# Summing both parts of each interaction by one VectorE addition, in a quantum-style recommendation tower on one Trainium2 core

## The chip, the cores and the metric

The kernel runs on one core of a Trainium2 chip. Time is device microseconds of one execution; the figure for a kernel is the median of its runs. Engines: TensorE (PE, matmuls; PEld are its weight loads), VectorE (DVE), ScalarE (ACT), GpSimd (POOL) and SyncE (SP), which here issues the DMAs. SBUF is the working memory, PSUM the memory that matmuls write (8 banks of 512 fp32 per partition).

## The reference, cut to what matters

Two encoders and an attention give, for each of 1024 rows and 4 slots n, complex vectors (attn_r, attn_i) of 512 elements. The part that the change touches comes next:

```
R = einsum('bnd,ned->bne', attn_r, int_Wr) - einsum('bnd,ned->bne', attn_i, int_Wi)
I = einsum('bnd,ned->bne', attn_r, int_Wi) + einsum('bnd,ned->bne', attn_i, int_Wr)
phase = arctan2(Ii * Rj - Ri * Ij, Ri * Rj + Ii * Ij)      # for each pair of slots i, j
f = cos(phase) * strength[..., None]
sup_r = einsum('bijd,bjd->bd', f, R)
sup_i = einsum('bijd,bjd->bd', f, I)
norm = sqrt(sum(sup_r ** 2 + sup_i ** 2, -1) + 1e-08)      # sup_r, sup_i are divided by it
```

Then come two measurement matrices, an amplitude, a layer norm with gelu, and three dense layers to one number per row.

## The kernel before

Rows lie on the 128 partitions. The encoders and the attention fill the first 2400 us; the stage from 2408 us on is the one that matters here. It goes over T = 8 tiles of 128 rows, and in each over N = 4 slots; a turn is one slot of one tile, counted g = 4t + n.

The complex interaction is made of three real products instead of four (weights prepared as planes): a first product F, and two others A and B, so that R = A + F and I = B + F. On TensorE, `interfere(t, n)` (L1846) writes F to bank 4 + n%2 (L1868), A to bank b = 2(n%2) and B to bank b + 1 (L1877), each by four matmuls of 128x512 in fp32, which the chip runs as two instructions each. So there are 24 matmul instructions in a turn, and two more for L1881: an identity matrix times the copy of F in SBUF (`kept`), accumulated onto bank b + 1. That makes I in PSUM. After a tile's four turns, `turn_sup` (L1883) transposes the superposition of two tiles before.

ScalarE, in the order written out in its `sup_tile` (L897): `keep_z` (L818) copies F from PSUM to `kept` (L824). `evac_z` (L826) copies I to `z_t` (L833), squares it from PSUM (L837), and, when VectorE has made R, squares that (L839). `root` (L841) makes an inverse square root of the magnitude by Ln and Exp (L845 to L852), with two table loads. `first_weights` (L880) makes eight products with `strength` for a half of the columns. `norm_root`, `norm_scale`, `norm_squares` and `evac_sup` belong to the superposition of two tiles before.

VectorE, in its `sup_tile` (L1547), per slot n: `magnitudes` (L1379; L1385 adds the squares), then a quarter of `superpose` for the tile before (`cosines` in slots 0 and 2, `g_sums` and `z_sums` in slots 1 and 3, among them L1422 to L1481), then `real_part` for the next slot (L1374; L1377: R = A + F into `z_t`), then `inverse` (L1391, L1393; it waits for `root`) and `phasors` (L1397).

GpSimd adds two planes of a finished superposition per tile (L1140) behind ScalarE's `evac_sup`. SP loads the weight planes into a ring of five and the attention tiles into two buffers; each load waits until the product that used the buffer is done (`z_first`, `z_part`).

TensorE's products A and B of turn g wait until the banks of turn g - 2 have been read: for `z_real` (VectorE has read bank b) and `sq_done` (ScalarE has read bank b + 1). F of turn g waits until the F of turn g - 2 has been kept. After the last tile, `measure` (L1913) goes on with the measurement products (L1939, L1910, L1956), whose first copies (`keep_first`, L944) stand on ScalarE behind the last `root`.

Of the kernel before, what the change touches and what calls it, by code (L numbers as in the profile page):

```python
# [20 lines left out]
ACT = mybir.ActivationFunctionType  # L21
ALU = mybir.AluOpType
AX = mybir.AxisListType

P = 128
# [9 lines left out]
D = 512  # L35
KD = D // P
N = 4
# [46 lines left out]
TILE_STEPS = 2 * HALF_STEPS  # L84
# [5 lines left out]
def build(nc, x_units, w_units, b1, cols, eye, mask_d, bv, ids, tbls, int_w, post_w, post_b, topz_w, top2_w,  # L90
          s_T, top_part, at_T, sup_d, int_c, y):
    with ExitStack() as ctx:
        def sb(name, shape, dt, where=ctx):
            return where.enter_context(nc.sbuf_tensor(name, shape, dt))

        def sem(name):
            return ctx.enter_context(nc.semaphore(name))

        ps = ctx.enter_context(nc.psum_tensor("ps", [P, 8, 512], F32))

        colt = sb("colt", [P, C_ALL], F32)
        ident = sb("ident", [P, P], F32)
# [65 lines left out]
        z_t = [sb(f"z_t{i}", [P, N, 2, D], F32, sup) for i in range(2)]  # L168
# [8 lines left out]
        sqr = sb("sqr", [P, 2, 2, D], F32, sup)  # L177
# [6 lines left out]
        kept = [sb(f"kept{i}", [P, D], F32, sup) for i in range(2)]  # L184
# [80 lines left out]
        z_kept = sem("z_kept")  # L265
        z_part = sem("z_part")
        at_in = [sem(f"at_in{i}") for i in range(2)]
        z_mm = sem("z_mm")
        z_evac = sem("z_evac")
        z_real = sem("z_real")  # L270
        sq_imag = sem("sq_imag")
        cur = sem("cur")
        sq_done = sem("sq_done")
        m_step = sem("m_step")
# [6 lines left out]
        sup_step = sem("sup_step")  # L281
# [301 lines left out]
        def _(act):  # L583
# [234 lines left out]
            def keep_z(t, n):  # L818
                act.wait_ge(z_first, t * N + n + 1)
                if not (isinstance(t, int) and t == 0 and n < 2):  # L820

                    act.wait_ge(z_mm, t * N + n - 1)
                    act.wait_ge(z_real, t * N + n - 1)
                act.activation(kept[n % 2][:, :], ps[:, 4 + n % 2, :], ACT.Identity).then_inc(z_kept, 1)  # L824

            def evac_z(t, par, n):  # L826
                bank = n % 2 * 2
                now = isinstance(t, int)
                act.wait_ge(z_mm, t * N + n + 1)
                if n == 0 and not (now and t < 2):  # L830

                    act.wait_ge(sup_step, t * TILE_STEPS - TILE_STEPS - 2)
                act.activation(z_t[par][:, n, 1, :], ps[:, bank + 1, :], ACT.Identity).then_inc(z_evac, 1)  # L833
                if not (now and t == 0 and n < 2):

                    act.wait_ge(rc_done, t * N + n - 1)
                act.activation(sqr[:, n % 2, 1, :], ps[:, bank + 1, :], ACT.Square).then_inc(sq_imag, 1)  # L837
                act.wait_ge(z_real, t * N + n + 1)
                act.activation(sqr[:, n % 2, 0, :], z_t[par][:, n, 0, :], ACT.Square).then_inc(sq_done, 1)  # L839

            def root(t, n, par):  # L841
                act.wait_ge(m_step, t * N + n + 1)
# [11 lines left out]
            def norm_squares(t, par):  # L854
                act.wait_ge(sup_step, t * TILE_STEPS + TILE_STEPS)
                if isinstance(t, int) and t == 0:
                    act.wait_ge(o_low, 16 * T)
                else:
                    act.wait_ge(nrm_sq, t)
                    act.wait_ge(st_evac, t * 2)  # L860
                act.activation(ps[:, 6:8, :], sup_t[par][:, :, :], ACT.Square, accum_out=norm[:, 0, par:par + 1]).then_inc(nrm_sq, 1)
# [35 lines left out]
            def sup_tile(t, par):  # L897

                now = isinstance(t, int)
                past = not now or t >= 2  # L900
                evac_z(t, par, 0)
                if past:
                    norm_squares(t - 2, par)
                keep_z(t, 1)
                root(t, 0, par)
                evac_z(t, par, 1)
                if not now or t >= 1:
                    first_weights(t - 1, 1 - par, 0)
                keep_z(t, 2)
                if past:  # L910
                    norm_root(t - 2, par)
                root(t, 1, par)
                evac_z(t, par, 2)
                keep_z(t, 3)
                if past:
                    norm_scale(t - 2, par)
                root(t, 2, par)
                evac_z(t, par, 3)
                if not now or t >= 1:
                    first_weights(t - 1, 1 - par, 1)  # L920
                if not (now and t == T - 1):
                    keep_z(t + 1, 0)
                if past:
                    evac_sup(t - 2, par)
                root(t, 3, par)
# [5 lines left out]
            with act.Fori(1, T // 2 - 1) as i:  # L931
                sup_tile(2 * i, 0)
                sup_tile(2 * i + 1, 1)
# [227 lines left out]
        def _(dve):  # L1161
# [209 lines left out]
            for t in range(1 + MATS, T):  # L1371
                value_tile(t, False)

            def real_part(t, par, n):  # L1374
                dve.wait_ge(z_part, (t * N + n) * 2 + 1)
                dve.wait_ge(z_kept, t * N + n + 1)
                dve.tensor_tensor(z_t[par][:, n, 0, :], ps[:, n % 2 * 2, :], kept[n % 2][:, :], ALU.add).then_inc(z_real, 1)  # L1377

            def magnitudes(t, par, n):  # L1379

# [166 lines left out]
            def sup_tile(t, par):  # L1547
                now = isinstance(t, int)
                past = not now or t >= 2
                for n in range(N):  # L1550
                    magnitudes(t, par, n)
                    if not (now and t == 0):
                        superpose(t - 1, 1 - par, n)
                    if n < 3:
                        real_part(t, par, n + 1)
                    elif not (now and t == T - 1):
                        real_part(t + 1, 1 - par, 0)
                    inverse(t, n)
                    if past and n == 0:
                        norm_eps(t - 2, par)  # L1560
                    if past and n == 1:
                        norm_rows(t - 2, par)
                    phasors(t, par, n)

            real_part(0, 0, 0)
            sup_tile(0, 0)
            sup_tile(1, 1)
            with dve.Fori(1, T // 2 - 1) as i:
# [62 lines left out]
        def _(pe):  # L1631
# [4 lines left out]
            for half in range(HALVES):  # L1636
                for e in range(2):
# [9 lines left out]
                    with pe.Fori(0, HC // 2) as hp:  # L1647
                        for par in range(2):
                            pe.wait_ge(h_evac, it(4 * HC) + hp * 8 + par * 4 + 4)
                            for j in range(8):  # L1650
# [4 lines left out]
                                for kk in range(2):  # L1655
                                    k = 2 * j + kk
                                    for bt in range(BT):
                                        if par == 0 and k == 0 and half + e:

                                            pe.wait_ge(s_evac, it(OC) + 1 - BT + bt + 1)  # L1660
                                        b = slice(bt * P, bt * P + P)
                                        w = slice(kk * 512, kk * 512 + 512)
                                        last = mm3(pe, ps[:, par * 4 + bt, :], x_hi[:, k, b], x_lo[:, k, b],
                                                   wh[:, w], wl[:, w], k == 0, k == KX - 1)
# [11 lines left out]
                    for j in range(U_TOP):  # L1676
# [7 lines left out]
                        for kk in range(2):  # L1684
                            k = e * 8 + 2 * j + kk
                            for c in range(4):
                                w = slice(kk * 512 + c * P, kk * 512 + c * P + P)
                                last = mm3(pe, ps[:, c, :], wh[:, w], wl[:, w], x_hi[:, k, :], x_lo[:, k, :],
                                           2 * j + kk == 0, 2 * j + kk == 7)
# [156 lines left out]
            def interfere(t, n):  # L1846
                g, b, a = N * t + n, n % 2 * 2, at_t[n % 2]

                def weights(p):
                    if n == 0:  # L1850
                        if t == 0:
                            pe.wait_ge(int_in[p], 16)
                        return fixed_w[p]
                    r = t * 9 + (n - 1) * 3 + p
                    pe.wait_ge(ring_in[r % RING], r // RING * 16 + 16)
                    return ring_w[r % RING]

                pe.wait_ge(at_in[n % 2], t * 32 + n // 2 * 16 + 16)
                if g == 0:
                    pe.wait_ge(wo_evac, 8 * T)  # L1860
                    pe.wait_ge(o_sum, KD * T)
                    pe.wait_ge(o_low, 16 * T)
                if g >= 2:

                    pe.wait_ge(z_kept, g - 1)
                w = weights(0)
                for k in range(KD):
                    last = pe.matmul(ps[:, 4 + n % 2, :], a[:, 2, k, :], w[:, k, :], start=(k == 0), stop=(k == KD - 1))  # L1868
                last.then_inc(z_first, 1)
                if g >= 2:  # L1870

                    pe.wait_ge(z_real, g - 1)
                    pe.wait_ge(sq_done, g - 1)
                for e in range(2):
                    w = weights(1 + e)
                    for k in range(KD):
                        last = pe.matmul(ps[:, b + e, :], a[:, 1 - e, k, :], w[:, k, :], start=(k == 0), stop=(e == 0 and k == KD - 1))  # L1877
                    last.then_inc(z_part, 1)

                pe.wait_ge(z_kept, g + 1)  # L1880
                pe.matmul(ps[:, b + 1, :], ident[:, :], kept[n % 2][:, :], start=False, stop=True).then_inc(z_mm, 1)  # L1881

            def turn_sup(t, par):  # L1883

# [242 lines left out]
```

## Time and profile before

| | us |
|---|---|
| median of 3 runs (2959.64 to 2962.56) | 2959.8 |
| the profiled execution | 2959.81 |
| its span | 2958.0 |
| TensorE busy, share of the span | 2913.3, 98% |
| VectorE | 1258.6, 43% |
| ScalarE | 1265.2, 43% |
| GpSimd | 993.0, 34% |

The span lies within the profiled execution; 1.8 us are around it. Busy times count an engine's instructions, not its waits. A matmul's end is modelled, so a busy TensorE is not one at its peak. The chain is the work that ended last, followed back at each step to what released it. In the rows below a time in square brackets is what the engine stood idle before the first instruction of the row, and the arrow names what ended that.

### The profile page before, as it was taken

The page shows a single profiled execution, that of the slowest core. Times are in us where ns is not written, and L with a number is a line of the kernel's source. Part 1 is how long each engine was busy: PE and PEld are TensorE (multiplying, and loading weights), DVE is VectorE, ACT ScalarE, POOL GpSimd, SP SyncE. Part 2 cuts the span into 40 slices and gives each one's busy share as a digit, 9 for nine tenths or more (in the row PEclk, how much of TensorE's full clock was granted, in tenths as well). Part 3 has the DMA queues.
Part 4 walks back from the last instruction along what each step waited for, and adds up shares of the span by engine and source line. Part 5 has one row for each costly group of instructions (what it writes and reads, how often), then busy time and mean ns, then how long its engine had stood idle before and what let it go on. Part 6 is the DMA issues. An engine that isn't in the chain of part 4 may idle for free.

```text
span 2958.0 us, 34918 instructions
## 1 busy us (share of the span) xinstructions
PE 2913.3 (98%) x12862; PEld 2240.0 (76%) x12862; DVE 1258.6 (43%) x1716; ACT 1265.2 (43%) x1661; POOL 993.0 (34%) x502
## 2 busy tenths in 40 slices
PE   9999999999999999999999999999999999999998
PEld 7887888878888788887888888878889864444453
DVE  3131000320012300114017888885455337999972
ACT  2132121232212312123238878873434347988732
POOL 4434444455444344444642112124333440000010
PEclk9999999999999999999999999999999999999999
DMA  5333333344333333333531101113464477878620
GB/s 180 99 100 121 118 116 99 101 146 146 117 101 102 114 118 121 101 102 109 176 121 41 46 28 37 48 64 115 166 218 142 142 260 271 303 277 303 225 79 0
DMA packets 179220, 389.83 MB, mean 132 GB/s; under 512 B 12721, under 2 KB 105649, under 8 KB 168498
## 3 DMA queue, kind: packets, MB, share of 16 engines
q1 hardware_dynamic: 138978, 362.08, 36.5%
q10 hardware_dynamic: 39120, 26.38, 2.9%
q8 instruction: 61, 1.00, 0.1%
q0 software_dynamic: 1024, 0.07, 0.1%
q14 instruction: 37, 0.30, 0.0%
HBM read 327.13 MB, written 61.35 MB: 131 GB/s over the span
## 4 chain that ended last, share of the span: by engine, by line
PE 84%; DVE 9%; ACT 4%; issue 3%; POOL 0%; DVEq 0%; ACTq 0%; POOLq 0%
PE ps L344 25%; PE ps L345 25%; PE ps L346 25%; PE ps L1804 2%; DVE pp L1422 2%; PE ps L1877 1%; PE ps L1996 1%; DVE hT_hi L1164 1%; PE ps L1910 1%; PE ps L1969 1%; DVE hT_lo L1166 1%; PE ps L1956 1%; DVE pp L1426 1%; PE ps L1868 1%; PE ps L1939 1%
## 5 line engine op out<-in xcount | busy, mean ns | idle before, releaser
L1047 POOL TENSOR_TENSOR w_lo<-raw,w_hi 128x1024 fp32r<-128x1024 f32 x272 | 655.0, 2408 | 834.5 <-ACT w_hi L605 721.7
L605 ACT ACTIVATE w_hi<-raw 128x1024 fp32r<-128x1024 f32 x224 | 237.5, 1060 | 928.6 <-PE ps L346 924.3
L344 PE MATMUL ps<-hT_hi,w_lo 128*128 128x512 f32 x1024 | 404.4, 395 | 9.2 <-DVE hT_lo L1166 5.3
L344 PE MATMUL ps<-w_hi,x_lo 128*128 128x512 f32 x1024 | 399.1, 390 | 2.7 <-POOL w_lo L1047 2.7
L346 PE MATMUL ps<-w_hi,x_hi 128*128 128x512 f32 x1024 | 399.0, 390 | 0.0
L345 PE MATMUL ps<-w_lo,x_hi 128*128 128x512 f32 x1024 | 398.9, 390 | 0.0
L346 PE MATMUL ps<-hT_hi,w_hi 128*128 128x512 f32 x1024 | 398.7, 389 | 0.0
L345 PE MATMUL ps<-hT_lo,w_hi 128*128 128x512 f32 x1024 | 398.5, 389 | 0.0
L1224 DVE TENSOR_SCALAR stage<-ps,colt 128x512 f32<-128x512 f32 x64 | 48.1, 751 | 607.3 <-PE ps L346 596.9
L1191 DVE TENSOR_TENSOR h<-ps,b1row 128x512 f32<-128x512 f32 x64 | 39.8, 684 | 618.3 <-PE ps L346 618.3
L344 PEld LDWEIGHTS ps<-hT_hi,w_lo 128*128 128x128 f32 x1024 | 192.3, 188 | 54.5 <-DVE hT_lo L1166 12.6
L344 PEld LDWEIGHTS ps<-w_hi,x_lo 128*128 128x128 f32 x1024 | 192.7, 188 | 44.4 <-POOL w_lo L1047 4.3
L345 PEld LDWEIGHTS ps<-w_lo,x_hi 128*128 128x128 f32 x1024 | 192.7, 188 | 40.1
L346 PEld LDWEIGHTS ps<-hT_hi,w_hi 128*128 128x128 f32 x1024 | 192.2, 188 | 40.2
L346 PEld LDWEIGHTS ps<-w_hi,x_hi 128*128 128x128 f32 x1024 | 192.5, 188 | 39.8
L345 PEld LDWEIGHTS ps<-hT_lo,w_hi 128*128 128x128 f32 x1024 | 192.5, 188 | 37.3
L1077 POOL TENSOR_TENSOR s_lo<-raw,s_hi 128x512 fp32r<-128x512 f32 x72 | 90.9, 1299 | 344.8 <-ACT s_hi L719 344.8
L344 PE MATMUL ps<-s_hi,x_lo 128*128 128x512 f32 x512 | 200.7, 392 | 0.9 <-DVEq L1227 0.9
L345 PE MATMUL ps<-s_lo,x_hi 128*128 128x512 f32 x512 | 200.8, 392 | 0.0
L346 PE MATMUL ps<-s_hi,x_hi 128*128 128x512 f32 x512 | 200.7, 392 | 0.0
L784 ACT ACTIVATE o_hi<-ps 64x512 fp32r<-64x512 f32 x128 | 75.9, 593 | 159.8 <-PE ps L1804 157.3
L689 ACT ACTIVATE w_hi<-raw 128x1024 fp32r<-128x1024 f32 x48 | 50.9, 1061 | 196.8 <-PE ps L346 196.8
(205 smaller groups left out, 5280.8 us busy)
## 6 DMA issues: line engine op xcount, KB each, us to landing
raw<-in_w_units SPq DMA_DIRECT2D x272, 512.0 KB, 3.5
int_b<-int_c SPq DMA_DIRECT2D x38, 1024.0 KB, 5.9
raw<-s_T SPq DMA_DIRECT2D x64, 512.0 KB, 4.1
at_t<-at_T SPq DMA_DIRECT2D x32, 768.0 KB, 6.9
int_b<-in_int_w SPq DMA_DIRECT2D x19, 1024.0 KB, 5.6
s_T<-stage ACTq DMA_DIRECT2D x64, 256.0 KB, 2.3
at_T<-out_st SPq DMA_DIRECT2D x64, 256.0 KB, 4.7
int_a<-int_c SPq DMA_DIRECT2D x14, 1024.0 KB, 6.3
```

Of the source, the lines that this page charges most:

```text
L344: pe.matmul(out, ll, rh, start=start, stop=False)
L345: pe.matmul(out, lh, rl, start=False, stop=False)
L346: return pe.matmul(out, lh, rh, start=False, stop=stop)
L605: act.activation(w_hi[u_slot(u, static)][:, :], raw[static % RAW][:, :], ACT.Identity).then_inc(hi_done, 1)
L689: act.activation(w_hi[u % SPLIT][:, :], raw[st % RAW][:, :], ACT.Identity).then_inc(hi_done, 1)
L784: act.activation(o_hi[HD * hh:HD * hh + HD, e, :, sub * P:sub * P + P], ps[HD * e:HD * e + HD, b:b + 2, :].rearrange("p k (c z q) -> p (k ...
L1047: pool.tensor_tensor(lo, raw[slot][:, :].rearrange("p (k b) -> p k b", k=2) if len(lo.shape) == 3 else raw[slot][:, :], hi.bitcast(F32), A ...
L1077: low = pool.tensor_tensor(s_lo[slot][:, e, kd, :].rearrange("p (s n b) -> p s n b", n=N, s=SUB), src, s_hi[slot][:, e, kd, :].bitcast(F32 ...
L1191: dve.tensor_tensor(h[:, bt, hc * 512:hc * 512 + 512], ps[:, (hc % 2) * 4 + bt, :], b1row[hc % 2][:, :], ALU.add).then_inc(h_evac, 1)
L1224: dve.tensor_scalar(stage[oc % 2][:, :], ps[:, oc % 4, :], col(e * C_ENC + C_B2 + oc), None, ALU.add).then_inc(s_evac, 1)
L1422: dve.tensor_tensor(pp[:, k:k + c, :, :], ph[par][:, i, :, x].unsqueeze(1).to_broadcast((P, c, 2, W_COLS)), ph[par][:, i + 1:N, :, x], ALU ...
L1804: last = pe.matmul(ps[:, 4 + sub % 2 * 2 + hd // 4, hd % 4 * P:hd % 4 * P + P], v_t[sub % 2][:, hd, :, :].rearrange("p e d -> p (e d)"), w ...
```

## The change

The identity product and ScalarE's copy of I go. TensorE ends the accumulation of B at its own four matmuls, as it does for A. VectorE's addition takes both banks at once: A and B (128 x 2 x 512 in PSUM) plus `kept`, broadcast over the two parts, into both parts of `z_t`. It waits for B (`z_part` at 2 per turn) where the old one waited for A. ScalarE squares both parts in one instruction of 128x1024 from `z_t`, where it had one of 512 from PSUM and one of 512 from SBUF. One semaphore, `z_sum`, takes the place of four: it frees TensorE's banks and `kept`, and releases the squares. ScalarE's wait on `sup_step` ahead of L833 goes, and so does its wait on `z_mm`. The order of the remaining work on every engine stays.

```diff
             def keep_z(t, n):
                 act.wait_ge(z_first, t * N + n + 1)
                 if not (isinstance(t, int) and t == 0 and n < 2):
-                    act.wait_ge(z_mm, t * N + n - 1)
-                    act.wait_ge(z_real, t * N + n - 1)
+                    act.wait_ge(z_sum, t * N + n - 1)
                 act.activation(kept[n % 2][:, :], ps[:, 4 + n % 2, :], ACT.Identity).then_inc(z_kept, 1)
-            def evac_z(t, par, n):
-                bank = n % 2 * 2
-                now = isinstance(t, int)
-                act.wait_ge(z_mm, t * N + n + 1)
-                if n == 0 and not (now and t < 2):
-                    act.wait_ge(sup_step, t * TILE_STEPS - TILE_STEPS - 2)
-                act.activation(z_t[par][:, n, 1, :], ps[:, bank + 1, :], ACT.Identity).then_inc(z_evac, 1)
-                if not (now and t == 0 and n < 2):
+            def squares(t, par, n):
+                act.wait_ge(z_sum, t * N + n + 1)
+                if not (isinstance(t, int) and t == 0 and n < 2):
                     act.wait_ge(rc_done, t * N + n - 1)
-                act.activation(sqr[:, n % 2, 1, :], ps[:, bank + 1, :], ACT.Square).then_inc(sq_imag, 1)
-                act.wait_ge(z_real, t * N + n + 1)
-                act.activation(sqr[:, n % 2, 0, :], z_t[par][:, n, 0, :], ACT.Square).then_inc(sq_done, 1)
+                act.activation(sqr[:, n % 2, :, :], z_t[par][:, n, :, :], ACT.Square).then_inc(sq_done, 1)
...
-            def real_part(t, par, n):
-                dve.wait_ge(z_part, (t * N + n) * 2 + 1)
+            def whole_z(t, par, n):
+                dve.wait_ge(z_part, (t * N + n) * 2 + 2)
                 dve.wait_ge(z_kept, t * N + n + 1)
-                dve.tensor_tensor(z_t[par][:, n, 0, :], ps[:, n % 2 * 2, :], kept[n % 2][:, :], ALU.add).then_inc(z_real, 1)
+                dve.tensor_tensor(z_t[par][:, n, :, :], ps[:, n % 2 * 2:n % 2 * 2 + 2, :],
+                                  kept[n % 2][:, :].unsqueeze(1).to_broadcast((P, 2, D)), ALU.add).then_inc(z_sum, 1)
...
                 last.then_inc(z_first, 1)
                 if g >= 2:
-                    pe.wait_ge(z_real, g - 1)
-                    pe.wait_ge(sq_done, g - 1)
+                    pe.wait_ge(z_sum, g - 1)
                 for e in range(2):
                     w = weights(1 + e)
                     for k in range(KD):
-                        last = pe.matmul(ps[:, b + e, :], a[:, 1 - e, k, :], w[:, k, :], start=(k == 0), stop=(e == 0 and k == KD - 1))
+                        last = pe.matmul(ps[:, b + e, :], a[:, 1 - e, k, :], w[:, k, :], start=(k == 0), stop=(k == KD - 1))
                     last.then_inc(z_part, 1)
-                pe.wait_ge(z_kept, g + 1)
-                pe.matmul(ps[:, b + 1, :], ident[:, :], kept[n % 2][:, :], start=False, stop=True).then_inc(z_mm, 1)
```

The callers change by name only: `squares` stands where `evac_z` stood, `whole_z` where `real_part` stood.

## Rows read from the trace of the kernel before

**Rows 1.** The page, busy time of the engines over the span.

```profile
PE 2913.3 (98%) x12862; PEld 2240.0 (76%) x12862; DVE 1258.6 (43%) x1716; ACT 1265.2 (43%) x1661; POOL 993.0 (34%) x502
```

**Rows 2.** Stretches: length, busy PE, PEld, DVE, ACT, POOL; clock, DMA share, GB/s.

```profile
2440.00:2480.00 40.00, 40.00 (x95) 17.72 (x94) 24.13 (x32) 28.69 (x44) 0.00 (x0) 1.00 0.75 274
2640.00:2680.00 40.00, 38.44 (x90) 16.57 (x89) 38.41 (x49) 35.99 (x59) 1.41 (x1) 1.00 0.76 265
```

**Rows 3.** The chain in order of time: start, length (us), work.

```profile
2412.30 6.87 PE ps L1877 x16
2419.17 0.86 PE ps L1881 x2
...
2474.96 0.87 PE ps L1881 x2
```

**Rows 4.** Timeline of TensorE: start, length, work, idle before it.

```profile
2621.97 1.12 PE L1881 MATMUL ps<-kept,ident 128*128 128x512 f32 x2 [0.20 <-ACT kept L824]
...
2764.85 1.12 PE L1881 MATMUL ps<-kept,ident 128*128 128x512 f32 x2 [1.23 <-ACT kept L824]
...
2795.39 5.40 PE L1910 MATMUL ps<-int_b,int_a 128*128 128x512 f32 x8 [3.59 <-ACT kept L944]
2800.62 3.60 PE L1956 MATMUL ps<-int_b,int_a 128*128 128x512 f32 x8
```

**Rows 5.** Timeline of VectorE, from turn 4 on.

```profile
2460.41 0.69 DVE L1377 TENSOR_TENSOR z_t<-ps,kept 128x512 f32<-128x512 f32 x1 [4.54 <-PE ps L1877]
2463.32 0.69 DVE L1391 SCALAR_TENSOR_TENSOR mm<-mm,sqr 128x512 f32<-128x512 f32 x1 [2.22 <-ACT sqr L852]
...
2466.33 0.69 DVE L1385 SCALAR_TENSOR_TENSOR mm<-sqr 128x512 f32<-128x512 f32 x1 [0.33 <-ACT sqr L839]
...
2475.02 0.68 DVE L1377 TENSOR_TENSOR z_t<-ps,kept 128x512 f32<-128x512 f32 x1
...
2481.04 1.23 DVE L1466 TENSOR_TENSOR g_t<-g_t,pp 128x1024 f32<-128x1024 f32 x1 [0.57 <-ACT pp L894]
```

**Rows 6.** Timeline of VectorE, from slot 1 of tile 4 on.

```profile
2616.53 0.68 DVE L1377 TENSOR_TENSOR z_t<-ps,kept 128x512 f32<-128x512 f32 x1
...
2618.57 1.22 DVE L1397 TENSOR_TENSOR ph<-z_t,mm 128x1024 f32<-128x1024 f32 x1
2619.71 0.68 DVE L1385 SCALAR_TENSOR_TENSOR mm<-sqr 128x512 f32<-128x512 f32 x1
...
2623.28 2.29 DVE L1473 TENSOR_TENSOR ph<-z_t,g_t 128x2048 f32<-128x2048 f32 x1
...
2629.19 0.69 DVE L1391 SCALAR_TENSOR_TENSOR mm<-mm,sqr 128x512 f32<-128x512 f32 x1 [0.94 <-ACT sqr L852]
...
2647.13 3.24 DVE L1473 TENSOR_TENSOR ph<-z_t,g_t 128x2048 f32<-128x2048 f32 x1
```

**Rows 7.** Waits from 2408 us on: who for whom, total us, times, longest.

```profile
DVE mm L1391 <- ACT sqr L852: 14.6, 10, 2.2
```

**Rows 8.** Line 1881: instructions, ns min/median/max, first and last start.

```profile
L1881 PE MATMUL ps<-kept,ident x64: 592/592/697, 2419.0 to 2776.5; 128*128 128x512 f32 x64
```

**Rows 9.** Timeline of ScalarE in tile 4.

```profile
2617.24 0.63 ACT L839 ACTIVATE sqr<-z_t 128x512 f32<-128x512 f32 x1 [2.70 <-DVE z_t L1377]
...
2623.45 1.28 ACT L845 ACT_TABLE_LOAD   x1
...
2628.54 0.61 ACT L852 ACTIVATE sqr<-sqr 128x512 f32<-128x512 f32 x1
2629.06 0.58 ACT L833 ACTIVATE z_t<-ps 128x512 f32<-128x512 f32 x1
...
2653.85 1.02 ACT L861 ACTIVATE ps<-sup_t 128x1024 f32<-128x1024 f32 x1
```

**Rows 10.** Timeline of VectorE in the last stage.

```profile
2817.97 0.75 DVE L1502 TENSOR_SCALAR sup_t<-sup_t,norm 128x1024 f32<-128x1024 f32 x1
```

**Rows 11.** Timeline of GpSimd in tile 4.

```profile
2646.82 1.41 POOL L1140 TENSOR_TENSOR st<-st 128x512 f32<-128x512 f32 x1 [46.20 <-ACT st L878]
```

More of the change, by code:

```diff
@@ L267, in build @@
         at_in = [sem(f"at_in{i}") for i in range(2)]
[L268 to L271, printed above, removed]
+        z_sum = sem("z_sum")
         cur = sem("cur")
@@ L900, in sup_tile @@
                 past = not now or t >= 2
-                evac_z(t, par, 0)
+                squares(t, par, 0)
                 if past:
@@ L905, in sup_tile @@
                 root(t, 0, par)
-                evac_z(t, par, 1)
+                squares(t, par, 1)
                 if not now or t >= 1:
@@ L912, in sup_tile @@
                 root(t, 1, par)
-                evac_z(t, par, 2)
+                squares(t, par, 2)
                 keep_z(t, 3)
@@ L917, in sup_tile @@
                 root(t, 2, par)
-                evac_z(t, par, 3)
+                squares(t, par, 3)
                 if not now or t >= 1:
@@ L1554, in sup_tile @@
                     if n < 3:
-                        real_part(t, par, n + 1)
+                        whole_z(t, par, n + 1)
                     elif not (now and t == T - 1):
-                        real_part(t + 1, 1 - par, 0)
+                        whole_z(t + 1, 1 - par, 0)
                     inverse(t, n)
@@ L1563, in sup_tile @@
                     phasors(t, par, n)
-            real_part(0, 0, 0)
+            whole_z(0, 0, 0)
             sup_tile(0, 0)
```

## The prediction

> **What bounds the kernel now.** The page's first part comes first: TensorE is busy 98% of the span, VectorE and ScalarE 43% [rows 1]. That is a mean over stages, and the change touches one stage only, the interactions and their superposition, from 2408.6 us on. So the second view is that of stretches: in 2440 to 2480 us TensorE is full (40.00 of 40) and VectorE busy for 24.13; in 2640 to 2680 both look full, 38.44 and 38.41 [rows 2]. Two full engines don't say which sets the pace; the chain does. To 2474.96 us it is matmuls without a break: per turn 6.87 us for the second and third product (L1877, 16 matmuls), 0.86 for the identity product (L1881), and for the first product (L1868), with eight such matmuls, half of L1877's, 3.43; the last of them stands at 2474.96 [rows 3], and after it no matmul is in the chain before 2795.39 [rows 4]. Between these it runs over VectorE, with one excursion to ScalarE per tile. VectorE's own times show the same: in tile 0 and up to turn 4 (g = 4t + n) it waits for the product, 4.54 us before L1377 at 2460.41, and for ScalarE behind it, 2.22 before L1391; after L1385 at 2466.33 one wait of 0.57 is left at 2481.04 [rows 5], and from tile 2 on one per tile before L1391 of slot 1, 0.94 us in the tile shown [rows 6]; the view of waits has ten before L1391, 14.6 us, four of them 2.22, so that six of 0.95 stay for tiles 2 to 7 [rows 7]. TensorE goes on back-to-back beyond 2475, to 2621.97, only because it had run ahead into its second pair of banks [rows 4].
>
> So there are two regimes: turns 0 to 4 go at TensorE's rate, the other 27 at VectorE's.
>
> The Trainium skill (Perfetto Trace Analysis, Identifying the Most-Contended Engine) takes occupancy as a fair measure for VectorE but not matmul busy time for TensorE. The trace agrees: of two engines at 96% of that stretch only VectorE lies in the chain.
>
> **The change part by part.**
>
> TensorE loses two instructions, 0.86 us together, in each of 32 turns (64 in all [rows 8]): 27.5 us of work. Only what lies in the first regime counts. Products of turn 0 end at 2419.17 [rows 3]; a turn now costs 3.43 + 6.87 = 10.30, so turn 4's last product ends at 2419.17 + 4 x 10.30 = 2460.37. VectorE now waits for this last product, where it waited for the second one; before, that came at 2460.4 as well, since four identity products (3.44) lay ahead of it and a third product of 3.43 behind it. So the new addition of turn 4 starts where the old one did. The gain comes behind it. Before, L1391 stood 2.22 us for the root of turn 3, which ScalarE had begun behind the evacuations [rows 5]. Now turn 3's products end at 2450.07; addition, L1391, L1393, L1397 and L1385 bring m to ScalarE some 4.4 us later, and a root takes 5.7 (2623.45 to 2629.15 [rows 9]): ended at 2460.2, before it is asked for. So the sequence runs as in the steady state, where L1377 to L1385 take 3.18 us (2616.53 to 2619.71 [rows 6]), plus the longer addition, 0.54 (below): 2460.41 + 3.72 = 2464.13 in place of 2466.33. VectorE's regime begins 2.2 us earlier.
>
> VectorE's L1377 goes from 128x512 to 128x1024. No row has an addition of 1024 with a PSUM input. Below: L1502 does 1024 in 0.75 us, though with one tensor input [rows 10]; above: two L1377 end to end, 2 x 0.68 = 1.37. The nearest is L1397, whose two inputs are as in the new line, one broadcast over both parts, but both in SBUF: 1.22 us [rows 6]. At 512 the PSUM addition (0.68) is as long as L1391 from SBUF (0.69), so I take 1.22, an increment of 0.54. Turns 5 to 31: 27 x 0.54 = + 14.6 us. TensorE is in time: turn 5's last product ends at 2470.7, VectorE comes to it at 2475.02 - 2.2 = 2472.8, and the margin grows by the difference of the rates. Without that cover the operations queued behind the addition on VectorE (L1391, L1393, L1397, L1385) would wait, and ScalarE's squares with them.
>
> ScalarE loses L833 and L837 (0.58 us each) and gets one Square of 1024 for L839. In slot 1 the two cost nothing: ScalarE stood idle for 2.70 us behind them until VectorE's addition was done [rows 9]. On the path the square counts: from the end of slot 1's addition ScalarE does square, first_weights, keep_z, norm_root and root (2617.24 to 2629.15), and VectorE waits for that at L1391. The square grows from 0.63 (L839) to 1.02 (L861 is a Square of 1024) [rows 9], + 0.39, VectorE's own path there by 0.54; the wait of 0.94 falls to 0.79 in six tiles: - 0.9. The 0.57 in tile 1 came from the identity product by way of L833 and goes: - 0.6. In the other slots root ends before it is asked for.
>
> Semaphores: ScalarE's wait on sup_step goes, since VectorE, which reads z_t, now writes it. SP's loads wait on z_first and z_part, which stay; in the first regime they are asked for 0.86 us per turn sooner. I cost that at nothing, since TensorE has no gap for data at the old rate; if weights came late, up to the 2.2 would be lost.
>
> The tail: at 2795.39 TensorE enters the chain again, released by ScalarE's L944 [rows 4], which stands behind the last root and so behind the longer square: + 0.4.
>
> Sum: - 2.2 + 14.6 - 0.9 - 0.6 + 0.4 = + 11.3 us. The profiled execution took 2959.81 us (span 2958.0 and 1.8 around it), the median of the runs is 2959.8: **2971.1 us**.
>
> Bounds of the addition: at 0.75 the increment is 0.07, the start 0.5 better and ScalarE's wait 1.26: - 2.7 + 1.9 + 1.9 - 0.6 + 0.4 = + 0.9, 2960.7. At 1.37: - 2.0 + 18.6 - 1.8 - 0.6 + 0.4 = + 14.6, 2974.4. Another unknown is GpSimd: L1140 falls on the second L1473 of a tile, which then takes 3.24 in place of 2.29 [rows 6, 11], six times. ScalarE, which releases L1140, comes 0.4 later against VectorE, still beside L1473, so I leave it; if it missed, - 5.7, and if all 1.41 of it were paid, + 2.8.
>
> **The rivals.** (a) Faster: TensorE keeps the pace as long as it runs without a gap, to its first wait at 2621.97, before turn 18's identity product. Then 18 turns give 0.86 each, 15.5; only 14 additions, 7.6, are paid, with 0.6 less for four waits and 0.4 in the tail: - 8.1, 2951.7. It decides if VectorE's operations between 2475 and 2622 wait for products. For it stands TensorE's full row; against it VectorE's rows, whose waits there are ScalarE's and under 1 us [rows 5, 6].
>
> (b) No difference: the longer addition runs at L1502's rate, 2960.7 as above. Against it: L1397, with two inputs, takes 1.22.
>
> (c) Much slower: TensorE, now with gaps, falls to the lower of its two clock levels. After a gap of 3.59 us eight matmuls took 5.40 us, where eight of their kind take 3.60; after one of 1.23 us two took 1.12, as after one of 0.20 [rows 4]. Now a gap has 2.0 us in the mean: a tile took 47.2 us (three of them from 2475.02 to 2616.53 [rows 5, 6]) and takes 49.2, a turn 12.3, less 10.3. Even 1.8 us lost in each turn, 12.1, would stay under 12.3. Only with whole turns at 1.2 GHz, 20.6 us, would TensorE decide: 27 x 8.3 = + 224, about 3180. The Trainium skill (TensorE: Matmul & The Clock Gate, HAM oscillation) tells of a kernel whose waits bring the lower clock back in every round; by that rule it would be (c), and the rows so far show it for the gap of 3.59 only.
>
> **How the numbers follow.** VectorE's rate decides, around 2971.1: 0.82, of which 0.02 lie within 0.2% of before. (b), or a GpSimd collision that goes away together with a cheaper addition: 0.08. (a): 0.07. (c): 0.03. A measurement of this kernel can tell some 0.2% (5.9 us) from no change. So faster 0.07, same 0.10, slower 0.83. The range for 8 in 10 goes from 2963 (collisions gone and 2 us more) to 2977 (the dear addition and most of the full collision price).
>
> **What would show it.** L1377's successor at 128x1024, 32 times at 1.22 us; no L1881, L833, L837; one Square of 1024, 32 times at 1.02. L1385's successor of turn 4 at about 2464.1; then 49.2 us a tile, with a wait of 0.8 before slot 1's L1391. TensorE: gaps of 1 to 3 us before the second product, released by VectorE's addition; the tail's L1910 at about 2806.7. I am wrong if the tile period stays at 47.2 (the addition is cheap), if VectorE waits for products after turn 5, or if the granted clock falls in the stage.

## The result: 0.4% slower, and the profile after

The changed kernel took 2971.32 us (median of 6 runs, 2970.21 to 2973.28); six runs of the kernel before beside it had a median of 2961.08 (2959.64 to 2962.56). The ratio is 1.0036 [1.0026, 1.0046]: 10.2 us slower, and the interval lies above the 0.2% that can be told from no change. The forecast was 2971.1. The profiled execution of the changed kernel took 2973.28 us, with a span of 2971.4; it is the slowest of the six, while the one of the kernel before (2959.81) is among its faster ones.

In the changed kernel `whole_z` has its addition at L1365 (before L1377), `squares` its Square at L827, the inverse of the root begins at L1380 (L1391), phasors stand at L1386 (L1397), the magnitudes at L1374 (L1385). On TensorE the first product is L1857, the other two L1865, the transposes of `turn_sup` L1877; the measurement's second piece is L1895 (L1910).

The page, busy time of the engines, answers to [rows 1]:

```profile
PE 2900.3 (98%) x12798; PEld 2236.4 (75%) x12798; DVE 1272.8 (43%) x1716; ACT 1248.6 (42%) x1597; POOL 999.8 (34%) x502
```

64 instructions are gone from TensorE and 64 from ScalarE; VectorE has as many as before and is busy 14.2 us longer. TensorE shows only 13.0 us less for 27.5 us of work taken away, since some of the rest ran at a lower clock:

Stretches of the kernel after (columns as in [rows 2]):

```profile
2440.00:2480.00 40.00, 40.00 (x95) 17.71 (x94) 27.73 (x34) 28.93 (x40) 0.00 (x0) 1.00 0.81 305
2600.00:2640.00 40.00, 33.69 (x80) 15.51 (x80) 38.62 (x44) 34.56 (x48) 1.30 (x1) 0.91 0.88 329
2640.00:2680.00 40.00, 39.31 (x92) 17.10 (x90) 39.33 (x45) 31.03 (x48) 3.30 (x1) 1.00 0.71 251
```

In the first stretch TensorE is still full. From 2480 to 2800 us VectorE is busy for at least 38.30 us of 40 in every stretch, while TensorE drops to 33.69 to 35.51 in those with one of its gaps (below), where the granted clock is 0.91 to 0.96.

The chain of waits (start, length, work) of the kernel after, where its first regime ends:

```profile
2407.15 3.67 PE ps L1857 x8
2410.83 6.87 PE ps L1865 x16
...
2452.03 6.88 PE ps L1865 x16
2458.93 1.23 DVE z_t L1365
```

This answers to [rows 3]. Matmuls run without a break for five turns, now of 10.30 us each, and the chain goes over to VectorE 51.78 us after the stage began (2460.41 - 2408.63 = 51.78 in the prediction's working). Before, the last matmul in the chain stood at 2474.96.

VectorE's timeline answers to [rows 5, 6]:

```profile
2458.93 1.23 DVE L1365 TENSOR_TENSOR z_t<-ps,kept 128x1024 f32<-128x1024 f32 x1 [5.89 <-PE ps L1865]
2460.07 0.68 DVE L1380 SCALAR_TENSOR_TENSOR mm<-mm,sqr 128x512 f32<-128x512 f32 x1
...
2462.66 0.68 DVE L1374 SCALAR_TENSOR_TENSOR mm<-sqr 128x512 f32<-128x512 f32 x1
...
2471.33 1.22 DVE L1365 TENSOR_TENSOR z_t<-ps,kept 128x1024 f32<-128x1024 f32 x1
...
2477.42 1.23 DVE L1455 TENSOR_TENSOR g_t<-g_t,pp 128x1024 f32<-128x1024 f32 x1
...
2618.70 1.22 DVE L1365 TENSOR_TENSOR z_t<-ps,kept 128x1024 f32<-128x1024 f32 x1
...
2632.32 0.69 DVE L1380 SCALAR_TENSOR_TENSOR mm<-mm,sqr 128x512 f32<-128x512 f32 x1 [0.84 <-ACT sqr L840]
...
2650.80 2.29 DVE L1462 TENSOR_TENSOR ph<-z_t,g_t 128x2048 f32<-128x2048 f32 x1
2653.12 2.17 DVE L1465 TENSOR_TENSOR ph<-ph 128x1024 f32<-128x1024 f32 x1
```

At 2460.07 the inverse follows the addition at once: the 2.22 us that VectorE stood there before are gone. At 2477.42 the 0.57 of [rows 5] is gone. Three tiles lie between the additions at 2471.33 and 2618.70, 147.37 us, 49.12 a tile. The 0.84 at 2632.32 is the wait that stays once per tile.

Groups by line and shape, 2405 to 2815 us (busy us, mean ns | idle before, and what ended it):

```profile
L1365 DVE TENSOR_TENSOR z_t<-ps,kept 128x1024 f32<-128x1024 f32 x32 | 39.0, 1218 | 35.7 <-PE ps L1865 35.7
L1462 DVE TENSOR_TENSOR ph<-z_t,g_t 128x2048 f32<-128x2048 f32 x14 | 34.0, 2427 | 0.5
L827 ACT ACTIVATE sqr<-z_t 128x1024 f32<-128x1024 f32 x32 | 33.7, 1055 | 77.2 <-DVE z_t L1365 77.2
L1465 DVE TENSOR_TENSOR ph<-ph 128x1024 f32<-128x1024 f32 x14 | 20.9, 1496 | 0.5
```

The view of waits in the same stretch (us in total, times, longest):

```profile
DVE z_t L1365 <- PE ps L1865: 35.7, 5, 10.8
PE ps L1877 <- ACT sup_t L857: 31.6, 6, 6.3
...
DVE mm L1380 <- ACT sqr L840: 5.1, 6, 0.9
```

VectorE waits for a product in five turns and in none of the other 27. TensorE's waits are the second line: once per tile from tile 2 on, for ScalarE's `norm_scale` (L857), ahead of the transposes. TensorE's timeline, one such place and the two ends of the stage:

```profile
2407.15 3.67 PE L1857 MATMUL ps<-int_a,at_t 128*128 128x512 f32 x8 [1.66 <-ACT out_im L797]
...
2635.05 1.97 PE L1877 MATMUL ps<-ident,sup_t 128*128 128x128 f32 x8 [6.31 <-ACT sup_t L857]
2636.81 4.73 PE L1857 MATMUL ps<-int_a,at_t 128*128 128x512 f32 x8
2641.38 7.03 PE L1865 MATMUL ps<-int_a,at_t 128*128 128x512 f32 x16
...
2805.62 5.40 PE L1895 MATMUL ps<-int_b,int_a 128*128 128x512 f32 x8 [3.59 <-ACT kept L932]
```

**Where the time went.** From the stage's first matmul to the measurement's second piece (L1895, before L1910) there are now 2805.62 - 2407.15 = 398.47 us; before, 2795.39 - 2408.63 = 386.76: **+ 11.71 us**. This length, "the stage" below, is the yardstick for every run (one profiled execution of each), since two other parts of the profiled executions differ, and by all that the runs show not through the change. The stage began 1.48 us sooner, though nothing ahead of it was touched. And from L1895 to the end of the span it took 165.8 us where it took 162.6, 3.2 more: near the end the chain has one product of 32 matmuls at 16.44 us (L1981), in the kernel before 13.98 (granted clock 0.85 and 1.00), and four matmuls at 3.59 where they took 2.82. The longer piece is no work of the change: it takes 16.50 and 15.68 in runs A and E below, whose additions have the old size, and 13.98 in C and D, which make both parts on VectorE. What makes the last stage's clock fall in some executions is not settled here. -1.48 + 11.71 + 3.2 gives 13.4, the difference of the two profiled executions (13.47); by medians it is 10.2.

### The profile page after: what moved, and what is told of

It reads as the page before. It is cut to its first block, busy times and chain, and to the rows that moved or that the text cites. A ratio compares the mean times of both kernels' runs of the same rounds, so it can differ in the third digit from the quotient of the medians.

```text
span 2971.4 us, 34737 instructions
## 1 busy us (share of the span) xinstructions
PE 2900.3 (98%) x12798; PEld 2236.4 (75%) x12798; DVE 1272.8 (43%) x1716; ACT 1248.6 (42%) x1597; POOL 999.8 (34%) x502
## 4 chain that ended last, share of the span: by engine, by line
PE 84%; DVE 10%; ACT 3%; issue 3%; POOL 0%; DVEq 0%; ACTq 0%; POOLq 0%
PE ps L341 25%; PE ps L342 25%; PE ps L343 25%; PE ps L1793 2%; DVE pp L1411 2%; PE ps L1865 1%; PE ps L1981 1%; DVE z_t L1365 1%; DVE hT_hi L1152 1%; DVE pp L1415 1%; PE ps L1895 1%; PE ps L1954 1%; DVE hT_lo L1154 1%; PE ps L1941 1%; ACT g_t L877 1%
## 5 line engine op out<-in xcount | busy, mean ns | idle before, releaser
L1035 POOL TENSOR_TENSOR w_lo<-raw,w_hi 128x1024 fp32r<-128x1024 f32 x272 | 654.9, 2408 | 834.7 <-ACT w_hi L602 722.0
L602 ACT ACTIVATE w_hi<-raw 128x1024 fp32r<-128x1024 f32 x224 | 237.5, 1060 | 928.8 <-PE ps L343 924.2
L1128 POOL TENSOR_TENSOR st<-st 128x512 f32<-128x512 f32 x6 | 16.2, 2699 | 368.3 <-ACT st L866 368.3
```

What stands on the lines that cost most here:

```text
L602: act.activation(w_hi[u_slot(u, static)][:, :], raw[static % RAW][:, :], ACT.Identity).then_inc(hi_done, 1)
L1035: pool.tensor_tensor(lo, raw[slot][:, :].rearrange("p (k b) -> p k b", k=2) if len(lo.shape) == 3 else raw[slot][:, :], hi.bitcast(F32), A ...
```

## Experiments

Theory: five turns at TensorE's rate, 27 at VectorE's, so that the longer addition is paid 27 times, and taking work from TensorE gives something five times only. The rivals are that TensorE's rate holds for longer, that the lower clock has a price, and that the addition's price isn't the whole of it. The ratios are to the kernel before on the same chip: 2960.65 us for A to D, 2960.76 for E to H, 2959.67 for I. Where a run is set against the kernel after by medians, the two were timed beside different runs of the kernel before, up to 1.4 us apart.

| kernel | median us | ratio to before [95%] | stage us |
|---|---|---|---|
| before | 2961.08 | | 386.76 |
| after | 2971.32 | 1.0036 [1.0026, 1.0046] | 398.47 |
| A: before without the identity product | 2955.44 | 0.9981 [0.9972, 0.9990] | 382.21 |
| B: after, addition of one half | 2960.33 | 1.0000 [0.9991, 1.0009] | 386.83 |
| C: after, an idle product on TensorE | 2974.96 | 1.0049 [1.0036, 1.0063] | 402.74 |
| D: after, two additions | 2972.59 | 1.0038 [1.0024, 1.0051] | 399.45 |
| E: before, one table load less per tile | 2954.87 | 0.9978 [0.9969, 0.9988] | 380.47 |
| F: after, one table load less per tile | 2966.22 | 1.0018 [1.0009, 1.0027] | 392.89 |
| G: the change in turns 0 to 4 alone | 2958.09 | 0.9992 [0.9983, 1.0001] | 383.88 |
| H: G and E together | 2952.18 | 0.9973 [0.9962, 0.9983] | 377.61 |
| I: after, GpSimd's addition twice | 2978.14 | 1.0059 [1.0045, 1.0072] | 403.34 |

**A. What TensorE's relief is worth alone.** The kernel before, with the identity product taken out and everything else left:

```diff
...
-                    act.wait_ge(z_mm, t * N + n - 1)
+                    act.wait_ge(z_part, (t * N + n - 1) * 2)
...
-                act.wait_ge(z_mm, t * N + n + 1)
+                act.wait_ge(z_part, (t * N + n + 1) * 2)
...
-                pe.wait_ge(z_kept, g + 1)
-                pe.matmul(ps[:, b + 1, :], ident[:, :], kept[n % 2][:, :], start=False, stop=True).then_inc(z_mm, 1)
```

> The kernel before with the identity product alone taken out; I then lacks F, so this kernel leaves out that part of the sum. ScalarE's copies and VectorE's addition of 512 stay. Theory (VectorE sets the rate from turn 4 on): only the first regime gains. Turn 4's product A ends 3.4 us sooner, L1391 then waits for the root of turn 3 until 2459.9 in place of 2463.3, so L1385 of turn 4 comes 3.8 us sooner; the waits of tile 1 (0.57 and 0.15) go: -4.5 us against before, 2956.6 on a median of 2961.1. Rival (TensorE keeps the pace as long as it runs without a gap): 18 turns of 0.86, -15.5 us, 2945.6; if in all turns, -27.5, 2933.6.

Measured: 2955.44, 5.2 us less by medians, and 4.55 less in the stage. Turn 4's magnitudes start 53.85 us after the stage's start, where the kernel before has 57.70: these 3.85 us and the two small waits of tile 1 make up the gain, as expected. The two ends of the stage, TensorE's timeline of A:

```profile
2406.45 3.67 PE L1867 MATMUL ps<-int_a,at_t 128*128 128x512 f32 x8 [1.66 <-ACT out_im L799]
...
2788.66 5.40 PE L1906 MATMUL ps<-int_b,int_a 128*128 128x512 f32 x8 [3.59 <-ACT kept L943]
```

So 27.5 us of work less on an engine that the page shows busy 98% of the time give some 5 us. The rivals that let TensorE's rate hold for 18 or for 32 turns (15.5 and 27.5 us less) fall.

**B. What the addition's length is worth.** The kernel after, with the addition at its old size (the imaginary part isn't made; its readers read R twice, so that their sizes stay):

```diff
-                dve.tensor_tensor(z_t[par][:, n, :, :], ps[:, n % 2 * 2:n % 2 * 2 + 2, :],
-                                  kept[n % 2][:, :].unsqueeze(1).to_broadcast((P, 2, D)), ALU.add).then_inc(z_sum, 1)
+                dve.tensor_tensor(z_t[par][:, n, 0, :], ps[:, n % 2 * 2, :], kept[n % 2][:, :], ALU.add).then_inc(z_sum, 1)
...
```

> The changed kernel with VectorE's addition for R alone (128x512), everything else in its size; the squares, phasors and sums read R twice, so I is left out of the result. Theory (VectorE's addition is paid in 27 turns): the regime starts 0.5 us sooner, 27 x 0.54 = 14.6 us go, and ScalarE's wait in six tiles grows from 0.84 to 1.38, +3.2: -11.9 against the changed kernel, about 2959.4. Rival (the loss comes from TensorE's gaps and its lower clock): TensorE does the same work and has the longer gaps, so no change, 2971.

Measured: 2960.33, 11.0 us under the kernel after by medians and 11.64 in the stage; its stage is that of the kernel before within 0.1 us. The readers take as long as they did (the Square 1.054 us, the phasors 1.225), so the addition is what differs. The addition's 14.4 us (27 times 0.534) go, turn 4 ends 0.55 sooner (54.96 us after the stage's start), and 3.2 come back as a longer wait for ScalarE: 11.7. The view of waits of B:

```profile
DVE mm L1379 <- ACT sqr L840: 8.3, 6, 1.4
```

8.3 us where the kernel after has 5.1 and the kernel before 5.7. So the rest of the change nets nothing here: what the five cheaper turns and the 0.57 give, the waits take back. The slowdown is the addition's length.

**C. Does TensorE matter at all behind turn 4?** The kernel after gets a product of the old one's size into a bank that the next product overwrites:

```diff
                     w = weights(1 + e)
+                    if e == 0:
+                        pe.matmul(ps[:, b + 1, :], ident[:, :], w[:, 0, :], start=True, stop=True)
                     for k in range(KD):
```

> The changed kernel with an identity product put back on TensorE, two instructions of 0.86 us in each turn, into bank b + 1 before B starts there (B then overwrites it, the result is unchanged). Theory (TensorE is off the path behind turn 4): only the five turns of the first regime pay, +4.3 us, 2975.6; TensorE's gap before the transposes, one per tile, shrinks from about 5 to about 2 us. Rival 1 (TensorE's time counts in every turn): +27.5, 2998.8. Rival 2 (the lower clock behind the long gaps costs time, some 2 us in each of six tiles): the gaps get short, the clock stays up, and the kernel is faster or equal, 2963 to 2971.

Measured: 2974.96, 3.6 us more by medians, 4.27 in the stage: five times 0.86 is 4.3. In the other 27 turns 23 us of TensorE's work went into its gaps. Two of its gaps, TensorE's timeline of C:

```profile
2589.95 1.09 PE L1879 MATMUL ps<-ident,sup_t 128*128 128x128 f32 x8 [2.58 <-ACT sup_t L857]
...
2739.23 1.97 PE L1879 MATMUL ps<-ident,sup_t 128*128 128x128 f32 x8 [3.97 <-ACT sup_t L857]
```

There are five gaps of 2.2 to 4.2 us, where the kernel after has six of 4.5 to 6.3; after the three short ones the eight transposes run at the upper of the clock's two levels (1.09 to 1.10 us), after the two long ones at the lower (1.97). A stage with more clock on TensorE is no shorter by it, since the five turns account for its whole difference: the lower clock costs the kernel after no time that could be seen.

**D. One instruction or two.** The kernel after, with an addition of 128x512 for each part:

```diff
...
+                dve.tensor_tensor(z_t[par][:, n, 0, :], ps[:, n % 2 * 2, :], kept[n % 2][:, :], ALU.add).then_inc(z_one, 1)
+                dve.tensor_tensor(z_t[par][:, n, 1, :], ps[:, n % 2 * 2 + 1, :], kept[n % 2][:, :], ALU.add).then_inc(z_sum, 1)
```

> The changed kernel with two additions of 512, one behind the other, in place of one of 1024. Theory (the price goes by elements): pitch 2 x 0.60 = 1.20 in place of 1.14, 27 x 0.06 = +1.6, less 0.4 for ScalarE's shorter wait: +1.2, about 2972.5. Rival (reading two PSUM banks, or the broadcast, makes the one instruction dear): two plain ones are cheaper, 2965 or less.

Measured: 2972.59, and 0.98 us more in the stage. By medians the two kernels can't be told apart. From the addition's start to the next instruction's start VectorE takes 1.13 us in the kernel after (2471.33 to 2472.46) and 1.20 here (2473.05 to 2474.25), so merging saves 0.07 us per turn: reading two banks and a broadcast input in one instruction brings that much and has no penalty.

**E, F. The wait that the longer square feeds.** VectorE's wait in slot 1 comes from ScalarE's chain behind the addition. In it stands a table load for one square root of 128x1. ScalarE's timeline of the kernel after:

```profile
2625.07 1.28 ACT L853 ACT_TABLE_LOAD   x1
2626.37 0.20 ACT L853 ACTIVATE norm<-norm 128x1 f32<-128x1 f32 x1
2626.59 1.28 ACT L833 ACT_TABLE_LOAD   x1
```

In E (from the kernel before) and F (from the kernel after) that root is made by Ln and Exp right behind the interaction root's own, while those tables are loaded:

```diff
...
                 act.activation(y, mm[:, n % 2, :], ACT.Ln).then_inc(log_done, 1)
+                if tn is not None:
+                    act.wait_ge(nrm_a, tn + 1)
+                    act.activation(norm[:, 2, par:par + 1], norm[:, 1, par:par + 1], ACT.Ln).then_inc(nrm_ln, 1)
...
                 act.activation(y, y, ACT.Exp, bias=quarter[:, :], scale=-0.5).then_inc(inv_made, 1)
+                if tn is not None:
+                    act.wait_ge(nrm_ln, tn + 1)
+                    act.activation(norm[:, 2, par:par + 1], norm[:, 2, par:par + 1], ACT.Exp, scale=0.5).then_inc(nrm_rt, 1)
...
-                if past:
-                    norm_root(t - 2, par)
-                root(t, 1, par)
+                root(t, 1, par, t - 2 if past else None)
```

> The kernel before with the same Ln and Exp for norm_root. Theory: the wait of 0.95 us in six tiles goes, -5.7 us against before, 2955.4 on a median of 2961.1. Rival (another wait takes its place, or TensorE, which had waited 0.2 to 1.2 us per turn for kept, becomes the bound): no change, 2961.

> The changed kernel with norm_root's Sqrt made as Exp(0.5 Ln) of a 128x1 value, each beside root's own Ln and Exp, so that its table load of 1.28 us goes from ScalarE's path between slot 1's addition and L1380. Theory (VectorE's only repeated wait, 0.84 us in six tiles, hangs on that path): the path gets about 1.1 us shorter, the wait goes, -5.0 us, 2966.3. Rival (another wait takes its place): 2971.

Measured: E 2954.87, 5.9 us less than before (6.29 in the stage); F 2966.22, 5.1 less than after (5.58 in the stage). In F no wait of VectorE for the inverse is left in tiles 2 to 7, and in E only the four of tile 0 are. The view of waits of E:

```profile
DVE mm L1396 <- ACT sqr L859: 8.9, 4, 2.2
```

So six waits of 0.85 to 0.95 us were on the path at their full length, in either kernel, as the sum had them. The gains, 6.29 and 5.58, are some 0.5 larger than the waits' sums, 5.7 and 5.1, because an instruction of VectorE that does not wait starts some 0.09 us before the one ahead of it ends (2472.46 behind an end at 2472.55 in the kernel after), which is no idle time in the view. The gain hardly depends on the change.

**G, H. Each regime with its own version.** If five turns are TensorE's and 27 VectorE's, the change belongs into the five. G makes turns 0 to 4 as the kernel after (`WHOLE` = 5), the others as before:

```diff
...
             def real_part(t, par, n):
+                if isinstance(t, int) and t * N + n < WHOLE:
+                    dve.wait_ge(z_part, (t * N + n) * 2 + 2)
+                    dve.wait_ge(z_kept, t * N + n + 1)
+                    dve.tensor_tensor(z_t[par][:, n, :, :], ps[:, n % 2 * 2:n % 2 * 2 + 2, :],
+                                      kept[n % 2][:, :].unsqueeze(1).to_broadcast((P, 2, D)), ALU.add).then_inc(z_real, 1)
+                    return
...
+                if g < WHOLE:
+                    return
...
+                if now and t * N + n < WHOLE:
+                    act.wait_ge(z_real, t * N + n + 1)
...
+                    act.activation(sqr[:, n % 2, :, :], z_t[par][:, n, :, :], ACT.Square).then_inc(sq_done, 1)
+                    return
```

> Turns 0 to 4 as in the changed kernel (one addition of 1024, no identity product), all others as before. Theory (two regimes): the gain of the first regime without the price of the second: L1385 of turn 4 comes 2.2 us sooner, the waits of 0.57 and 0.15 in tile 1 go: -2.9 us against before, 2958.2 on a median of 2961.1. Rival (one regime, at VectorE's rate throughout): +2.7 for five longer additions, 2963.8.

> Both: turns 0 to 4 as in the changed kernel, and norm_root by Ln and Exp. Theory: -2.9 - 5.7 = -8.6 us against before, 2952.5 on a median of 2961.1. Rival (the two gains overlap, since VectorE runs up against TensorE once it no longer waits for ScalarE): no more than the better of them, about -5.7, 2955.4.

Measured: G 2958.09, 2.7 us less than before, 2.88 in the stage; its interval, up to 1.0001, just takes in no change. VectorE's timeline of G:

```profile
2459.63 1.23 DVE L1386 TENSOR_TENSOR z_t<-ps,kept 128x1024 f32<-128x1024 f32 x1 [5.89 <-PE ps L1892]
...
2463.36 0.68 DVE L1399 SCALAR_TENSOR_TENSOR mm<-sqr 128x512 f32<-128x512 f32 x1
...
2472.03 0.68 DVE L1391 TENSOR_TENSOR z_t<-ps,kept 128x512 f32<-128x512 f32 x1
```

The last magnitudes of turn 4 stand 55.50 us after the stage's start (2407.86), as in the kernel after (55.51), where the kernel before has 57.70; from there VectorE goes on at the old, shorter addition. That is the change's gain by itself: 2.2 us, and the 0.57 wait. H, with E's root as well, took **2952.18**, 8.6 us less than the kernel before: 0.9973 [0.9962, 0.9983]. It is the version that beats both.

**I. What a collision with GpSimd costs.** GpSimd's addition per tile runs twice in a row:

```diff
...
                 pool.wait_ge(st_evac, t * 2 + 2)
+                pool.tensor_tensor(st2[:, par, 2, :, :], st2[:, par, 0, :, :], st2[:, par, 1, :, :], ALU.add).then_inc(sup_one, 1)
+                pool.wait_ge(sup_one, t + 1)
```

> The changed kernel with GpSimd's addition of two planes (L1128) made twice, one behind the other; the second writes the same values. In the changed kernel's trace L1128 takes 1.3 to 3.4 us and a neighbour on VectorE (L1465 or L1462) takes 0.95 more than else, once in each of six tiles. Theory (each such addition costs VectorE 0.95 us wherever it falls, and VectorE sets the rate): +5.7, 2977.0. Rival (the price is a chance of where it falls, the second one falls beside operations that it doesn't hold up, or into VectorE's wait for ScalarE): 2971.

Measured: 2978.14, 6.8 us more than after by medians, 4.87 in the stage. VectorE's timeline of I, with the two instructions that the pair meets:

```profile
2654.54 2.18 DVE L1468 TENSOR_TENSOR ph<-ph 128x1024 f32<-128x1024 f32 x1
2656.75 1.64 DVE L1473 TENSOR_TENSOR sup_t<-ph 128x512 f32<-128x512 f32 x1
```

They take 1.23 and 0.69 when GpSimd is still: each of its additions costs VectorE 0.95 us, whichever instruction it meets, six more of them 5.7. VectorE's whole busy time is 5.7 longer (1278.5 against 1272.8). The stage shows 4.87 of that, as the last of the six comes too late to count in it: in the last tile the pair meets VectorE at 2804.21 and 2807.48, behind the last magnitudes (2800.57), which are the last work of VectorE that the stage's end needs. Five of them make 4.75. The two profiled executions are 3.75 us apart; why the medians show more is not settled. A kernel without GpSimd's addition was not tried.

## Why the prediction came out, and which steps did not

**The regimes (held).** Five turns at TensorE's rate, 27 at VectorE's: the waits view has five waits of VectorE for a product, and A and C move the stage by 4.55 and 4.27 us, about five turns' worth, from either side. Rival (a) is out by A.

**The start of VectorE's regime, - 2.2 (held).** 55.51 us after the stage's start in place of 57.70: - 2.19. G has the same.

**The addition, + 14.6 (held).** 32 of 128x1024 at 1.218 us, taken from L1397's 1.22 in [rows 6]; the old one took 0.684. 27 times the difference is 14.4. D shows that two plain additions are no cheaper, so that no part of the price is owed to the odd shape. Rival (b) is out.

**ScalarE's wait, - 0.9, and the 0.57 (held, one a little off).** The six waits add up to 5.1 us, where six of 0.95 made 5.7: - 0.6 in place of - 0.9, as a wait fell to 0.84 (0.79 in the working). The Square takes 1.055 us where 1.02 was taken from [rows 9]. The 0.57 is gone.

**The tile and the sum (held).** 49.12 us a tile (49.2 in the prediction), + 11.71 in the stage against + 11.3; the terms as measured, - 2.2 + 14.4 - 0.6 - 0.6 + 0.4, make 11.4. By medians it is + 10.2, with some 3 us of interval to either side, and the head and the last stage move from execution to execution by as much as the whole of the remaining difference. That the forecast time and the median are 0.2 us apart is luck: the forecast was counted from 2959.8, and the kernel before had 2961.08 beside the changed one.

**The loads (held).** Weights are asked for sooner and come in time: the chain's matmuls have no break in the five turns.

**TensorE's gaps (missed).** The prediction had a gap of 1 to 3 us in each turn, before the second product, released by VectorE's addition. There is none of that kind. TensorE has one gap per tile, of 4.49 to 6.31 us, ahead of the transposes, released by ScalarE's `norm_scale`. The total was right: of 49.12 us TensorE's own work takes 4 x 10.30 and 0.93 for the transposes, so 7.0 are over. What was wrong is where they gather. The prediction let TensorE stand on VectorE's release of banks in each turn; the view of waits shows no such wait. The one wait in its program order that binds is that of `turn_sup`; behind it TensorE is late, and makes up 2 us (12.28 less 10.30) in each of four turns before it comes to the next one.

**The clock (a sign of being wrong that came without the loss).** The prediction said it would be wrong if the granted clock fell in the stage. It fell to 0.91 in stretches of 40 us such as 2600 to 2640, and the time came out as forecast all the same. Behind each of the six gaps the eight transposes take 1.76 to 1.97 us (1.04 before) and the product behind them 4.10 to 5.51 (3.60); then the rate is back. These 2 us or so per tile are part of the 7.0 that TensorE has over. C, with shorter gaps and little of the drop, is longer only by its five turns. The condition was the wrong one: not that the clock falls, but that it falls for longer than the slack lasts, as the working of rival (c) itself had it (20.6 us a turn against 12.3). The Trainium skill (TensorE: Matmul & The Clock Gate, HAM oscillation) describes a kernel whose waits for data bring back the lower clock in each round of its loop. The trace agrees, with waits for ScalarE, six times in eight tiles, and shows no loss by it. The gaps that came, 4.49 to 6.31 us, were also more than twice the 2.0 that the working of rival (c) had for one.

**The collision with GpSimd (place missed, price held).** It was to stay on the second 128x2048 instruction of a tile (L1473, now L1462). GpSimd's timeline of the kernel after:

```profile
2600.96 1.30 POOL L1128 TENSOR_TENSOR st<-st 128x512 f32<-128x512 f32 x1 [46.31 <-ACT st L866]
2650.91 3.30 POOL L1128 TENSOR_TENSOR st<-st 128x512 f32<-128x512 f32 x1 [48.65 <-ACT st L866]
```

In two tiles it does stay there (1.30 us on GpSimd, 3.24 on VectorE); in four GpSimd's addition takes 3.3 to 3.4, begins beside the 128x2048 without slowing it, and it is the next instruction that is longer (L1465, 2.17 for 1.23). Over all tiles, the two groups' means of 2427 and 1496 ns are 14 x 0.14 + 14 x 0.27 = 5.7 us above 2.29 and 1.23: the same as six times 0.95 before. So leaving it out of the sum was right, for a reason the prediction did not have: VectorE pays for it whichever of these instructions it meets, as I shows.

**The tail, + 0.4 (held).** From the start of the last turn's addition to L1895 it takes 13.08 us (2792.54 to 2805.62), where the kernel before takes 12.13 (2783.26 to 2795.39). Of the 0.95 more, 0.53 are the addition, and 0.42 the longer Square behind it, from which ScalarE runs without a wait to the copy that releases L1895.

## What to carry to other kernels

An engine that is busy 98% of the span need not set the pace: count the turns in which another engine's wait ends on it, and price a relief only there (here 5 of 32, 4.6 us for 27.5 of work). Work moved onto the engine that sets the pace is paid at full length in all the turns where it does so (here 27), and the price is best taken from the row of an instruction with the same size and number of inputs. Where the bound changes within a stage, give each part its own version (G, H); the Trainium skill (Perfetto Trace Analysis, Optimization Strategy) speaks of such regimes, and the runs here agree: in the stage G gained 2.88 us (2.7 by medians, with an interval that just takes in no change), where the change throughout cost 11.71.

## What the runs showed of the hardware beyond that

- VectorE's addition of two PSUM banks and a broadcast SBUF input takes 1.218 us at 128x1024 fp32, as long as one of that size from SBUF alone (1.23); at 128x512 it is 0.684 against 0.69. For two inputs, PSUM was neither slower nor faster.
- An addition of 128x512 on GpSimd costs a VectorE instruction beside it 0.95 us, and takes 1.3 to 3.4 us itself, by which instruction it meets.
- The length of TensorE's last gap alone did not tell the clock behind it. After 2.58 us the transposes of C ran at the upper of the two levels and after 3.97 at the lower; but after 3.59 us eight matmuls of 128x512 took 5.40 in the kernels before and after and 3.70 in G, and in F, as the third gap within 30 us, one of 1.89 was enough for 5.40. What tells these apart was not tested.
- One function of 128x1 on ScalarE cost 1.28 us for its table; two functions on tables loaded anyway cost 0.18 and 0.19 (E), and the kernel gained 5 to 6 us.
